# A transformer layer on eight cores: the first tiles' loads, norms and K projections in another order

## What was changed

K of tiles 2 to 5 goes to four extra buffers instead of two for tiles 2 and 3, and the second pair of working buffers also serves tile 5. The loads on SyncE's queue are spread around other chunks of Wk and Wv, and Wk's first load is issued once x's first tile has landed. VectorE does statistics and norm of tiles 0 to 3 one tile at a time. TensorE starts K(0) before it turns tile 1, and computes K(4) and K(5) between chunks of Wv; V(5), Q(0) and K'V(4) come ahead of the loop, which now begins at tile 6. ScalarE's and VectorE's programs are put in an order to match.

```diff
-        kx = [VB(2048 * 28, D), VB(2048 * 29, D)]
+        kx = [VB(2048 * c, D) for c in (28, 29, 12, 13)]
...
-            return [psV, psH.ap(), psK, psV][t] if t < 4 else psV
+            return [psV, psH.ap(), psK, psV, psK][t] if t < 5 else psV
...
-            return kx[t - 2] if t in (2, 3) else kbf[t % 2]
+            return kx[t - 2] if 2 <= t < 6 else kbf[t % 2]
...
-            return zf1 if t in (1, 3) else zf
+            return zf1 if t in (1, 3, 5) else zf
...
# SyncE
             x_load(0)
             sy.dma_start(identb[:, :], idb_d).then_inc(s_id, 16)
-            for t in range(1, 4):
-                x_load(t)
+            x_load(1)
+            x_load(2)
+            sy.wait_ge(s_wk[4], 16)
+            x_load(3)
             sy.dma_start(bk1b[:, :], bkb_d).then_inc(s_const, 16)
-            sy.wait_ge(s_wk[NCH - 1], 16)
             x_load(4)
             x_load(5)
+            sy.wait_ge(s_wv[5], 16)
+            x_load(6)
             sy.dma_start(be2b[:, :], be2_d).then_inc(s_be2, 16)
-            sy.wait_ge(s_wv[NCH - 1], 16)
-            x_load(6)
             x_load(7)
...
# GpSimd
+            gp.wait_ge(s_x[0], 16)
             for w in range(NCH):
                 gp.dma_start(wk_v[:, w, :], wk_d[w * P:(w + 1) * P, :]).then_inc(s_wk[w], 16)
...
# ScalarE
-            rstd(0)
-            rstd(1)
-            evac(0)
-            rstd(2)
-            evac(1)
-            rstd(3)
-            evac(2)
-            evac(3)
             for t in range(4):
+                rstd(t)
+                evac(t)
+            for t in range(3):
                 k_exp(t)
             rstd(4)
+            k_exp(3)
+            evac(4)
+            rstd(5)
+            k_exp(4)
+            evac(5)
+            k_exp(5)
             v_out(0)
             v_out(1)
...
# VectorE
-            stats(0)
-            norm(0)
-            stats(1)
-            norm(1)
-            stats(2)
-            stats(3)
-            norm(2)
+            for t in range(4):
+                stats(t)
+                norm(t)
...
             k_in(0)
             k_in(1)
             k_out(0)
+            stats(4)
             k_in(2)
+            norm(4)
             k_out(1)
             k_in(3)
-            stats(4)
-            norm(4)
             k_out(2)
-            k_out(3)
             stats(5)
             norm(5)
-            for t in range(4):
-                x_be2(t)
+            k_out(3)
+            k_in(4)
+            k_out(4)
+            k_in(5)
+            k_out(5)
             stats(6)
             norm(6)
...
# TensorE
+            def k_part(t, w):
+                if w == 0:
+                    te.wait_ge(a_ev, t + 1)
+                part(t, w, k_bank(t), wk_v, a_k)
+
+            def v_part(w):
+                te.wait_ge(s_wv[w], 16)
+                part(0, w, v_bank(0), wv_v, a_v)
+                part(1, w, v_bank(1), wv_v, a_v)
+
             src_tr(0)
-            src_tr(1)
             for w in range(NCH):
-                if w == 0:
-                    te.wait_ge(a_ev, 1)
                 te.wait_ge(s_wk[w], 16)
-                part(0, w, k_bank(0), wk_v, a_k)
+                k_part(0, w)
                 if w == 1:
-                    te.wait_ge(a_ev, 2)
-                    part(1, 0, k_bank(1), wk_v, a_k)
-                if w >= 1:
-                    part(1, w, k_bank(1), wk_v, a_k)
+                    src_tr(1)
+                if w == 2:
+                    for u in range(2):
+                        k_part(1, u)
+                if w >= 2:
+                    k_part(1, w)
                 if w == 3:
                     src_tr(2)
-                if w == 5:
-                    te.wait_ge(a_ev, 3)
-                    for u in range(5):
-                        part(2, u, k_bank(2), wk_v, a_k)
-                if w >= 5:
-                    part(2, w, k_bank(2), wk_v, a_k)
-                if w == 6:
-                    src_tr(3)
+                if w == 4:
+                    for u in range(4):
+                        k_part(2, u)
+                if w >= 4:
+                    k_part(2, w)
+            src_tr(3)
             te.wait_ge(a_ev, 4)
             te.wait_ge(a_z, 1)
             proj(3, k_bank(3), wk_v, a_k)
             te.wait_ge(a_z, 3)
-            for w in range(NCH):
-                te.wait_ge(s_wv[w], 16)
-                part(0, w, v_bank(0), wv_v, a_v)
-                part(1, w, v_bank(1), wv_v, a_v)
+            v_part(0)
             src_tr(4)
+            v_part(1)
+            te.wait_ge(a_ev, 5)
             te.wait_ge(a_z, 4)
+            proj(4, psK, wk_v, a_k)
+            v_part(2)
+            v_part(3)
+            src_tr(5)
+            v_part(4)
+            te.wait_ge(a_ev, 6)
+            te.wait_ge(a_z, 5)
+            proj(5, psK, wk_v, a_k)
+            for w in range(5, NCH):
+                v_part(w)
+            te.wait_ge(a_z, 6)
             proj(2, v_bank(2), wv_v, a_v)
             te.wait_ge(a_vb, 2)
             kv_sum(te, 0)
             proj(3, v_bank(3), wv_v, a_v)
             kv_sum(te, 1)
-            src_tr(5)
-            te.wait_ge(a_ev, 5)
             te.wait_ge(a_vb, 3)
-            proj(4, psK, wk_v, a_k)
+            proj(4, v_bank(4), wv_v, a_v)
             kv_sum(te, 2)
             te.wait_ge(a_vb, 4)
-            proj(4, psV, wv_v, a_v)
+            proj(5, v_bank(5), wv_v, a_v)
             kv_sum(te, 3)
-            for t in range(5, T):
+            q_proj(te, 0)
+            kv_sum(te, 4)
+            for t in range(6, T):
```

More of the change, by code:

```diff
@@ L254, in k_buf @@
         def k_buf(t):
-            return kx[t - 2] if t in (2, 3) else kbf[t % 2]
+            return kx[t - 2] if 2 <= t < 6 else kbf[t % 2]
         def z_buf(t):
-            return zf1 if t in (1, 3) else zf
+            return zf1 if t in (1, 3, 5) else zf
         def e_buf(t):
-            return ebf1 if t in (1, 3) else ebf
+            return ebf1 if t in (1, 3, 5) else ebf
         def k_free(eng, t, done):
-            if t >= 6:
+            if t >= 8:
                 eng.wait_ge(done, t - 1)
-            elif t >= 4:
-                eng.wait_ge(done, t - 3)
+            elif t >= 6:
+                eng.wait_ge(done, t - 5)
         def sync_a(sy):
@@ L398, in k_exp @@
                 sc.wait_ge(a_z, t + 1)
-                if t >= 4:
+                if t >= 6:
                     sc.wait_ge(a_kb, t)
@@ L427, in act_a @@
             sc.activation(rx[0][:, :], ec[:, :], AF.Exp)
-            rstd(0)
-            rstd(1)
-            evac(0)
-            rstd(2)
-            evac(1)
-            rstd(3)
-            evac(2)
-            evac(3)
             for t in range(4):
+                rstd(t)
+                evac(t)
+            for t in range(3):
                 k_exp(t)
             rstd(4)
+            k_exp(3)
[4 more added lines that the diff above has]
+            k_exp(5)
             v_out(0)
             v_out(1)
-            evac(4)
-            rstd(5)
+            rstd(6)
             v_out(2)
+            rstd(7)
             v_out(3)
-            evac(5)
-            rstd(6)
-            k_exp(4)
             v_out(4)
-            rstd(7)
-            for t in range(5, T):
+            q_exp(sc, 0)
+            v_out(5)
+            rstd(8)
+            src_scaled(8)
+            q_store(sc, 0)
+            for t in range(6, T):
                 k_exp(t)
@@ L475, in q_out @@
             elif t == 0:
-                v.wait_ge(a_kb, 4)
+                v.wait_ge(a_kb, 6)
             v.scalar_tensor_tensor(qn[t % 2][:, :], eq(t)[:, :], 1.0, q_val(t), ALU.min,
@@ L566, in dve_a @@
             v.memset(mhc[:, 0:1], -0.5).then_inc(a_mem, 1)
-            stats(0)
-            norm(0)
-            stats(1)
-            norm(1)
-            stats(2)
-            stats(3)
-            norm(2)
+            for t in range(4):
+                stats(t)
+                norm(t)
             v.wait_ge(s_const, 16)
             v.tensor_scalar(bk1b[:, :], bk1b[:, :], 1.0, None, ALU.add).then_inc(a_mem, 1)
-            norm(3)
             k_in(0)
@@ L579, in dve_a @@
             k_out(0)
+            stats(4)
             k_in(2)
+            norm(4)
             k_out(1)
             k_in(3)
-            stats(4)
-            norm(4)
             k_out(2)
-            k_out(3)
             stats(5)
             norm(5)
-            for t in range(4):
-                x_be2(t)
+            k_out(3)
[3 more added lines that the diff above has]
+            k_out(5)
             stats(6)
             norm(6)
-            k_in(4)
-            k_out(4)
+            x_be2(0)
+            x_be2(1)
             stats(7)
-            x_be2(4)
-            x_be2(5)
+            norm(7)
+            for t in range(2, 8):
+                x_be2(t)
             v.wait_ge(s_bq, 16)
             v.tensor_scalar(bq1b[:, :], bq1b[:, :], 1.0, None, ALU.add).then_inc(a_bq, 1)
-            for t in range(5, T):
+            q_in(v, 0)
```

(16 more changed lines are left out.)

## The program it belongs to

```python
# x: (8, 4096, 1024); one batch entry per core; H = 16 heads of DH = 64, FF = 4096
src = layernorm(x)
q, k, v = src @ Wq + bq, src @ Wk + bk, src @ Wv + bv
Q, K = elu(q) + 1, elu(k) + 1
KV = einsum('bshd,bshm->bhdm', K, v)
Z = 1 / (einsum('bshd,bhd->bsh', Q, K.sum(axis=1)) + EPS)
o = einsum('bshd,bhdm,bsh->bshm', Q, KV, Z)
x1 = layernorm(src + o @ Wo + bo) * g1 + be1
x = x + layernorm(x1 + gelu(x1 @ W1 + b1) @ W2 + b2) * g2 + be2
n = layernorm(x)
return x + n @ weight.T + pooled(n) @ disha     # pooled: sums over the 16 groups of 64 columns
```

## The kernel as it stood

| | before |
|---|---|
| median of 3 runs | 1512.06 us (1511.54 to 1650.64) |
| profiled execution | 1511.71 us |
| span of the slowest core in it | 1510.2 us |
| spans of the 8 cores | 1506.8 to 1510.2 us |
| TensorE matmuls busy | 1481.0 us (98%) |
| VectorE, ScalarE, GpSimd busy | 889.5, 483.0, 409.4 us |
| chain that ended last | TensorE 94%, DMA 2%, VectorE 1%, ScalarE 1% |

### Its profile

How to read it: one execution, slowest core, us unless ns; L and a number is a source line. 1 busy time by engine, 2 the same in 40 slices (tenths; PEclk the granted TensorE clock), 3 DMA queues, 4 the chain that set the end, 5 groups by cost and what they waited for, 6 DMA issues and landing times.

```text
span 1510.2 us, 26463 instructions; the slowest of 8 cores (1506.8 to 1510.2 us)
## 1 busy us (share of the span) xinstructions
PE 1481.0 (98%) x9122; PEld 877.5 (58%) x9122; DVE 889.5 (59%) x1161; ACT 483.0 (32%) x821; POOL 409.4 (27%) x398
## 2 busy tenths in 40 slices
PE   6999999998999999999999999999999999999998
PEld 2444444444566666666666666666666666666664
DVE  4678676766756555556556555555465565555235
ACT  2254444445332322222222223232223222232222
POOL 3223232324453222213222222222231222222110
PEclk9999999999999999999999999999999999999999
DMA  9987878978943413132322313131323223231111
GB/s 200 215 230 196 195 196 191 200 177 188 170 109 105 105 43 99 51 90 71 84 80 69 98 56 105 43 99 49 92 70 79 84 71 98 57 98 50 57 57 56
DMA packets 168945, 165.42 MB, mean 110 GB/s; under 512 B 124528, under 2 KB 124528, under 8 KB 168816
## 3 DMA queue, kind: packets, MB, share of 16 engines
q1 hardware_dynamic: 150528, 130.43, 31.4%
q0 software_dynamic: 14112, 25.70, 11.2%
q10 hardware_dynamic: 4176, 7.60, 1.3%
HBM read 118.08 MB, written 41.94 MB: 106 GB/s over the span
## 4 chain that ended last, share of the span: by engine, by line
PE 94%; DMA 2%; DVE 1%; issue 1%; ACT 1%; POOL 1%; DVEq 0%; ACTq 0%; POOLq 0%
PE psH L1468 29%; PE psY L1446 29%; PE psY L674 13%; PE psS L771 7%; PE psS L992 7%; PE psS L636 6%; DMA arena<-Wv 2%; PE psH L653 1%; PE psY L1641 1%; PE psY L636 1%; POOL arena L359 0%; POOL arena L361 0%; PE psH L1189 0%; PE psY L771 0%; ACT arena L383 0%
## 5 line engine op out<-in xcount | busy, mean ns | idle before, releaser
L1468 PE MATMUL psH<-arena 128*128 128x256 bf16 x4096 | 530.6, 273 | 0.0
L1446 PE MATMUL psY<-arena 128*128 128x512 bf16 x2000 | 515.6, 379 | 2.3 <-ACT arena L1370 1.9
L1370 ACT ACTIVATE arena<-psH,arena 128x256 bf16<-128x256 f32 x512 | 242.7, 474 | 774.9 <-PE psH L1468 772.8
L1468 PEld LDWEIGHTS psH<-arena 128*128 128x128 bf16 x4096 | 400.6, 98 | 154.2
L1446 PEld LDWEIGHTS psY<-arena 128*128 128x128 bf16 x2000 | 195.5, 98 | 130.3 <-issue 3.8
L674 PE MATMUL psY<-arena 128*128 128x512 bf16 x944 | 214.1, 380 | 0.7 <-DVE arena L555 0.7
L674 PEld LDWEIGHTS psY<-arena 128*128 128x128 bf16 x944 | 91.3, 98 | 105.5 <-issue 2.1
L932 DVE TENSOR_TENSOR arena<-psY,arena 128x512 f32<-128x512 f32 x64 | 40.0, 684 | 181.1 <-PE psY L1446 180.8
L821 POOL TENSOR_TENSOR arena<-arena 128x1024 f32<-128x1024 f32 x32 | 69.3, 2166 | 229.5 <-ACT arena L816 121.8
L762 POOL TENSOR_TENSOR arena<-arena 128x1024 f32<-128x1024 f32 x32 | 68.1, 2129 | 207.5 <-ACT arena L757 207.5
L335 POOL TENSOR_TENSOR arena<-arena 128x1024 f32<-128x1024 f32 x29 | 61.6, 2126 | 206.4 <-DVE arena L561 205.9
(11 more groups left out here) (153 smaller groups left out, 1306.5 us busy)
## 6 DMA issues: line engine op xcount, KB each, us to landing
arena<-x SPq DMA_DIRECT2D x64, 512.0 KB, 4.2
xb_s<-arena SPq DMA_DIRECT2D x32, 512.0 KB, 3.1
arena<-W POOLq DMA_DIRECT2D x64, 256.0 KB, 6.0
arena<-xb_s SPq DMA_DIRECT2D x32, 512.0 KB, 3.3
out<-arena SPq DMA_DIRECT2D x31, 512.0 KB, 2.9
arena<-q_s SPq DMA_DIRECT2D x32, 256.0 KB, 2.7
q_s<-arena ACTq DMA_DIRECT2D x28, 256.0 KB, 4.1
arena<-WfT SPq DMA_DIRECT2D x16, 256.0 KB, 6.2
```

The source lines that it names most:

```text
L1370: sc.activation(h_buf(n)[:, :], hbank[n % 2], AF.Gelu, bias=b1c[:, c:c + 1]).then_inc(b_g, 1)
L1446: ii = te.matmul(ybank[k], h_buf(n)[:, (k // 2) * P:(k // 2 + 1) * P], w2_v[c][:, (k % 2) * HALF:(k % 2 + 1) * HALF], start=(c == 0), stop ...
L1468: ii = te.matmul(hbank[n % 2], w1_v[c // NCH][:, w, (c % NCH) * P:(c % NCH + 1) * P], x1T[i % 2][:, w, :], start=(w == 0), stop=(w == NCH ...
```

## Expected

The prediction took TensorE, busy 98% of the span, to bound the kernel; 6.6 us to be had less 4.5 us of waits gave about 2 us won, so 1509.8 us, range 1506 to 1514.

## On the chip

Run time went up by 0.53%.

The changed kernel took 1519.85 us (median of 5 runs, 1519.44 to 1520.71) against 1512.06 us of the kernel before (5 runs; 1511.80 us without its highest, 1650.64 us). The ratio is 1.0053, with a 95% interval of 1.0042 to 1.0064: about 8 us slower, where 2 us faster was forecast.

What follows compares the result with a forecast made beforehand.

Steps and rivals of the forecast that it cites:

- TensorE bounds the kernel: Over the whole kernel: TensorE is busy 98% of the span and runs back to back from about 47 us on.
- time lost at the start reaches the end: First tiles: time won or lost while they start should reach the kernel's end nearly undiminished.
- 6.6 us of waits and slow matmuls: V of tiles 0 and 1 behind Wv's chunks: 5.5 us there, plus 1.1 us for slow turn and projection behind.
- K(4) and K(5) would fill them: Between Wv's chunks: K of tiles 4 and 5 with their turns, 7.8 us, fill the 6.6 us, ready only in part.
- The slow projection behind them: Behind V's 16 parts: a K projection takes 4.35 instead of 3.62 us; with the slow turn ahead, 1.1 us.
- the unhidden turn 3: Ahead of V: turn 3 stands unhidden, about as costly as K(0)'s earlier start is worth.
- The waits put at 1.7 us for turn 4, 3 us for K(4) and under 1 us elsewhere: TensorE waits for tiles 4 and 5, ready only in part; counted as 4.5 us in the net.
- the chain that releases K(4): VectorE's adds and minimums, 1.2 us each, and ScalarE's exponentials, 1.06, from near 27 us, release K(4) near 40 us.
- The sum, 6.6 less 4.5 us: Net over the first 70 us: 6.6 us to be had less 4.5 us of waits, about 2 us won.
- The way to slower: At K(4) and K(5): two new waits drop the clock, both run at half speed, ending at 1515 us; slower 0.01.

## Review

### Why the prediction was wrong

K(t) and V(t) are again the projections of tile t on Wk and Wv, and turn t its transposition by TensorE. V is entered when TensorE starts V(0) and V(1), part by part behind Wv's chunks: 16 parts.

**The main cause.** The kernel is slower because K(4) and K(5) were put between Wv's chunks, where they are not ready when TensorE comes to them. With only the new loads, norms and start up to K(3), and K(4) and K(5) left behind Wv, the kernel took 1512.10 us, 1.0004 of the kernel before; with the whole change 1518.98 us, 1.0049. (In both of these the DMA transposes were replaced by copies; the changed kernel as it stands took 1519.85 us.) The difference is 6.9 us (6.8 by the ratios), and the trace of the changed kernel shows where it is: the stretch from V's entry to V(2) takes 22.2 us on core 2 for 14.7 us of work. TensorE waits 1.70 us for the norm of tile 4, 3.11 us for the copy of turn 4 and 0.73 us for that of turn 5, and K(4) runs in 5.30 instead of 3.62 us.

**How the wait at K(4) arises.** The timeline of all engines of the changed kernel, core 2, has turn 4 on TensorE at 41.94 us (0.61 us) and then:

```profile
42.92 1.23 DVE L559 TENSOR_TENSOR arena<-psY,arena 128x1024 f32<-128x1024 f32 x1
...
44.29 1.06 ACT L405 ACTIVATE arena<-arena 128x1024 bf16<-128x1024 f32 x1 [3.53 <-DVE arena L559]
...
45.26 1.01 ACT L416 ACTIVATE arena<-psS 128x1024 bf16<-128x1024 bf16 x1
...
46.51 5.30 PE L675 MATMUL psY<-arena 128*128 128x512 bf16 x16 [3.11 <-ACT arena L416]
```

L559 is VectorE's add of tile 3, L405 ScalarE's exponential of it, L416 the copy of turn 4. The turned tile lies ready at 42.55 us, but ScalarE stands idle for 3.53 us, to 44.29, because the exponential of tile 3 comes first in its program and waits for the add. In one run the copy of turn 4 was put ahead of that exponential, and the inverse deviation of tile 4, which its norm waits for, ahead of the exponential of tile 2; nothing else differed. The kernel took 1515.55 us, 3.4 us less than the 1518.98 without that edit. The wait for tile 4's norm was gone, and 0.74 us were left at K(4), for the add of tile 3 that empties its bank. The Trainium skill, "PSUM — Partial Sum Buffer", section "Engine vs sequencer instructions", says that ScalarE's and VectorE's queues are strictly first in, first out; the trace agrees, with the copy starting at 45.26 us, when the exponential of 44.29 us and 1.06 us length is all but through.

**Point by point.**

- *That TensorE bounds the kernel and that time lost at the start reaches the end* was right: 9.3 us are lost by K'V(4), the first step behind which both kernels have done the same work, on core 2, and its span grew by 10.4 us.
- *That 6.6 us of waits and slow matmuls were to be had while V follows Wv's chunks, and that K(4) and K(5) would fill them,* is the step that failed. It rested on two things. First, it was read on the slowest core alone, where the 16 parts took 12.4 us before; on the seven others they took 9.6 to 11.2 us, on core 2 2.7 us over their work. (The slow projection behind them, worth 0.7 of the 6.6 us, is V(2) and not K's.) Second, it supposed that V would be entered as early as before. With the change V is entered at 39.4 us on core 2 instead of 34.9, and then Wv is no longer late: in the kernel with the new start alone, which enters V at 38.85 us (core 4), the 16 parts took 6.9 us, no wait among them. There was nothing left to fill, so the moved K(4) and K(5) could only add their waits.
- *That the unhidden turn 3 costs about what K(0)'s earlier start is worth* left out the load of tile 3. It now goes out when Wk's fifth chunk has landed, and VectorE's timeline after (core 2) shows its statistics waiting for it, and the adds of K(0) and K(1) behind them:

```profile
28.29 0.69 DVE L523 BATCH_NORM_STATS2 arena<-arena 128x6 f32<-128x512 f32 x1 [9.26 <-DMA arena<-x]
...
32.11 2.36 DVE L559 TENSOR_TENSOR arena<-psY,arena 128x1024 f32<-128x1024 f32 x2
```

  K(0) to K(2) end at 28.1 us, turn 3 can't start before 31.66 and K(3) not before 34.04 us. This mistake cost nothing by itself (1512.10 us), but it used up the gain that was forecast.
- *The waits put at 1.7 us for turn 4, 3 us for K(4) and under 1 us elsewhere* came out at 1.70, 3.11 and 0.73 us, in part by luck. The order of steps on ScalarE was read rightly. But the chain that releases K(4) was started at the end of K(2), near 27 us, and put K(4) near 40 us; VectorE's first add starts only at 32.11 us, and K(4) at 46.51. V's entry had moved later too, by 4.5 us on this core, so in the wait the two errors partly cancelled.
- *The sum, 6.6 less 4.5 us,* does not follow from its own terms: 1.7 and 3 and up to 1 us are 4.7 to 5.7, which leaves 0.9 to 1.9 us instead of 2. By the trace of core 2 its three terms are a gain of 2.7 us for the 6.6, a cost of 7.5 us (waits and the slow K(4)) for the 4.5, and 4.5 us for the later entry of V, which was put at nothing: 9.3 us slower.
- *The way to slower, that the new waits drop the clock and K(4) and K(5) run at half speed,* happened in part: K(4) was slow on seven of the eight cores (5.15 to 5.30 us), K(5) on none (3.61). The price named with it, 1515 us, was about 5 us too low; how it was worked out is not said.

**What stays open.** ScalarE's order around tile 4 accounts for 3.4 of the 6.9 us. The rest (K(5)'s wait, K(2)'s add behind tile 4's statistics, the slow matmuls) was not undone one by one; with tile 3 of x issued at the start as well, the kernel took 1514.31 us, still about 3 us behind. With K(4) and K(5) between the chunks, but the loads and the start up to K(3) of the kernel before, it took 1519.50 us, no better than the whole change; but there V waited 3.84 to 6.00 us for an add behind the statistics of tile 4, which the later load of that tile held up. So no run shows whether K(4) and K(5) between the chunks would pay with an early entry and every input ready. Nor did a run undo by itself the hold on Wk's first load until x's first tile has landed. The kernel with the new start alone kept it and was level. About 0.5 us on average is lost behind K'V(4); it was not followed.

### What to carry to other kernels

Before work is moved into idle time of the bounding engine, check that the idle time is still there once the other parts of the change are in: here one half of the change entered the stretch later and so removed the very waits that the other half was to fill. Then write down for each piece of moved work its chain on the other engines in their program order; a copy of 1 us behind an exponential that waits for something else left TensorE waiting for 3.1 us, and 0.74 us with the copy in front. And read a prize on several cores, not on the slowest alone.

### What the runs showed of the hardware that was not expected

**Short waits can bring the clock down, and the same waits need not.** The view by windows (window, length, TensorE busy, count, granted clock, DMA share, GB/s) of the kernel after, core 2:

```profile
31.60:36.00 4.40, 2.97 (x13) 0.50 1.07 248
39.40:46.50 7.10, 2.28 (x15) 1.00 1.08 183
48.00:50.00 2.00, 2.00 (x7) 0.50 1.01 244
```

Core 1 of the same execution, over its K(4), and core 2 of the kernel before:

```profile
45.70:49.50 3.80, 3.80 (x18) 1.00 1.06 250
```

```profile
31.00:47.00 16.00, 13.41 (x65) 1.00 1.05 215
```

A granted clock of 0.50 is the lower of the two levels, 1.2 GHz, and 1.00 the upper, 2.4 GHz. On core 2 turn 3, behind a wait of 3.56 us, and the start of K(3) ran at the lower level. From 39.4 to 46.5 us TensorE was busy for 2.28 of 7.10 us, its clock still at the upper level; K(4), behind the last of the waits, then fell to the lower one and took 5.30 us. On core 1 K(4) stood behind nearly the same waits (1.48 and 3.11 us) and ran in 3.61 us at the upper level. With ScalarE's order changed and tile 3 of x loaded early, K(5) behind a wait of 1.99 us took 5.30 us on one core and 3.61 us on seven. So a wait can cost another 1.7 us behind it, on some cores and not on others. The Trainium skill, "TensorE: Matmul & The Clock Gate", section "Part 1: The HAM clock gate", says that the clock follows how busy the array has been; the trace agrees with 1.00 in the kernel before, where it was busy 13.41 of 16 us.

**The loads share one budget.** In the first 20 us of the kernel after, core 2, the DMA view gives both queues (packets, MB, share of 16 engines' time):

```profile
q0 software_dynamic: 885, 1.63, 60.8%
q1 hardware_dynamic: 576, 1.61, 29.1%
```

Together they take 90% of the engines' time. For about the same MB landed, GpSimd's queue (q0), which turns the weights from float32 to bf16 on the way, took twice the time of SyncE's (q1). So the order of loads was a trade: with tile 3 of x and bk issued first, the part on Wk's first chunk started 2.7 us later on average over the cores (15.1 against 12.4 us), turn 3 only 0.7 us earlier (30.6 against 31.3), and the times of 1518.11 and 1518.73 us show no clear gain over the 1518.98 us without it.
